# Decay tiles of a selective scan moved from SBUF to two PSUM banks

### What is the reference?

```python
# attention, per batch (4) and head (8): S = 512 positions
scores = jnp.einsum('bdsh,bdth->bdst', q, k) / SCALE
weights = jax.nn.softmax(scores, axis=-1)
feats = jnp.einsum('bdst,bdth->bdsh', weights, v)
x = layernorm(x + feats @ Wo + bo)
...
# selective scan: 512 channels, 16 states, 512 steps
def step(state, inp):
    d, b, c, u = inp
    dA = jnp.exp(d[..., None] * A)
    state = state * dA + (d * u)[..., None] * b[:, None, :]
    y = jnp.einsum('bdn,bn->bd', state, c)
    return (state, y)
```

### What was edited?

ScalarE writes each decay block into one of two PSUM banks, by the parity of the block, and the scan reads it from there. A bank is written again only when the scan that read it has ended. To make room, scores have two banks instead of three and transposes one instead of two: a score now waits for the exponential of the block two before it in the same bank, and a transpose for the copy of the one before. TensorE issues the next score after the slot's transposes and weighing, ScalarE computes the next decays at the end of its slot, after its task. The fourth output block uses other banks, and the output products wait for the last scan. The SBUF tile `decay` stays, as scratch of softplus.

```diff
-        ps_s = [... psum_tensor(f"p1_ps_s{i}", [P, 512], F32)) for i in range(3)]
-        ps_t = [... psum_tensor(f"p1_ps_t{i}", [P, 512], F32)) for i in range(2)]
+        ps_s = [... psum_tensor(f"p1_ps_s{i}", [P, 512], F32)) for i in range(2)]
+        ps_t = ctx.enter_context(nc.psum_tensor("p1_ps_t", [P, 512], F32))
         ps_o = ctx.enter_context(nc.psum_tensor("p1_ps_o", [P, 512], F32))
-        wo_bank = [*ps_s, ps_o]
+        ps_d = [... psum_tensor(f"p1_ps_d{i}", [P, 512], F32)) for i in range(2)]
+        wo_bank = [*ps_s, ps_d[0], ps_o]
...
                 def score(h, i):
-                    exp_ready.wait(pe, b, max(n - 2, 0))
+                    exp_ready.wait(pe, b, max(n - 1, 0))
...
                 def turn(h, j):
-                    probT_ready.wait(pe, b, max(n - 1, 0))
+                    probT_ready.wait(pe, b, n)
...
                 for s in range(SLOTS):
-                    if s + 1 < SN:
-                        score(*divmod(s + 1, ST))
                     if TURN <= s < SN + TURN:
                         turn(*divmod(s - TURN, ST))
                     p, j = divmod(s - WEIGH, 2 * ST)
                     if 0 <= p and j < ST:
                         weigh(p, j)
+                    if s + 1 < SN:
+                        score(*divmod(s + 1, ST))
...
                     if s in PARTIAL:
                         exp_ready.wait(pe, b, SN)
                         feats_ready.wait(pe, b, NPAIR - 1)
+                        scanned.wait(pe, b, NS * FT)
                         weigh_out(PARTIAL[s], range(NPAIR - 1))
...
                 def decays(slot):
                     n = slot // 2
-                    if n >= 2 and slot % 2 == 0:
-                        scanned.wait(act, b, FT * (n - 1))
-                    for e in ((2, 3) if slot % 2 == 0 else (0, 1)):
-                        decay_ready.inc(act.activation(decay[:, n % 2, e, :], dt[:, e, :], ACT.Exp, scale=a_neg[:, e, n:n + 1]))
+                    for k, e in enumerate((2, 3) if slot % 2 == 0 else (0, 1)):
+                        if slot:
+                            scanned.wait(act, b, 2 * slot + k - 1)
+                        decay_ready.inc(act.activation(ps_d[k][:, :], dt[:, e, :], ACT.Exp, scale=a_neg[:, e, n:n + 1]))
...
-                    if s + 1 < SN:
-                        decays(s + 1)
                     if plan is inner:
                         ...
                     if s in plan.tasks and plan.tasks[s][2] == "act":
                         task(b, plan, *plan.tasks[s][:2])
+                    if s + 1 < SN:
+                        decays(s + 1)
...
-                    scanned.inc(dve.tensor_tensor_scan(hbuf[:, n % 2, e, :], decay[:, n % 2, e, :], hbuf[:, n % 2, e, :],
+                    scanned.inc(dve.tensor_tensor_scan(hbuf[:, n % 2, e, :], ps_d[e % 2][:, :], hbuf[:, n % 2, e, :],
                                                        0.0, ALU.mult, ALU.add))
```

More of the change, by code:

```diff
@@ L176, in attention_and_scan @@
         pp = [ctx.enter_context(nc.psum_tensor(f"p1_pp{i}", [P, 512], F32)) for i in range(2)]
-        ps_s = [ctx.enter_context(nc.psum_tensor(f"p1_ps_s{i}", [P, 512], F32)) for i in range(3)]
-        ps_t = [ctx.enter_context(nc.psum_tensor(f"p1_ps_t{i}", [P, 512], F32)) for i in range(2)]
+        ps_s = [ctx.enter_context(nc.psum_tensor(f"p1_ps_s{i}", [P, 512], F32)) for i in range(2)]
+        ps_t = ctx.enter_context(nc.psum_tensor("p1_ps_t", [P, 512], F32))
         ps_o = ctx.enter_context(nc.psum_tensor("p1_ps_o", [P, 512], F32))
-        wo_bank = [*ps_s, ps_o]
+        ps_d = [ctx.enter_context(nc.psum_tensor(f"p1_ps_d{i}", [P, 512], F32)) for i in range(2)]
+        wo_bank = [*ps_s, ps_d[0], ps_o]
         weights_in = {w: sig(f"weights_in1_{w}") for w in ("scan", "qkv", "wo")}
@@ L364, in score @@
                     n = ST * h + i
-                    exp_ready.wait(pe, b, max(n - 2, 0))
+                    exp_ready.wait(pe, b, max(n - 1, 0))
                     if i == 0:
                         pp_free["act"].wait(pe, b, plan.count("k", p) if p else 0)
-                    scores_ready.inc(pe.matmul(ps_s[n % 3][:, :], qT[r:r + HD, p % 2, i * P:(i + 1) * P],
+                    scores_ready.inc(pe.matmul(ps_s[n % 2][:, :], qT[r:r + HD, p % 2, i * P:(i + 1) * P],
                                                kT[r:r + HD, p % 2, :], start=True, stop=True))
@@ L377, in turn @@
                     for i in range(ST):
-                        mm = pe.transpose(ps_t[n % 2][:, i * P:(i + 1) * P], prob[:, h % 2, i, j * P:(j + 1) * P], ident[:, :])
+                        mm = pe.transpose(ps_t[:, i * P:(i + 1) * P], prob[:, h % 2, i, j * P:(j + 1) * P], ident[:, :])
                     turned.inc(mm)
@@ L511, in exp_scores @@
                         turned.wait(act, b, ST * (h - 1))
-                    exp_ready.inc(act.activation(prob[:, h % 2, i, :], ps_s[n % 3][:, :], ACT.Exp,
+                    exp_ready.inc(act.activation(prob[:, h % 2, i, :], ps_s[n % 2][:, :], ACT.Exp,
                                                  bias=nmax[:, h % 2, i:i + 1], accum_out=rsum[:, h % 2, i:i + 1]))
@@ L523, in copy_turned @@
                         weighed.wait(act, b, ST * (h // 2 - 1) + j + 1)
-                    probT_ready.inc(act.activation(probT[:, h % 2, j, :], ps_t[n % 2][:, :], ACT.Copy))
+                    probT_ready.inc(act.activation(probT[:, h % 2, j, :], ps_t[:, :], ACT.Copy))
                 def decays(slot):
                     n = slot // 2
-                    if n >= 2 and slot % 2 == 0:
-                        scanned.wait(act, b, FT * (n - 1))
-                    for e in ((2, 3) if slot % 2 == 0 else (0, 1)):
-                        decay_ready.inc(act.activation(decay[:, n % 2, e, :], dt[:, e, :], ACT.Exp, scale=a_neg[:, e, n:n + 1]))
+                    for k, e in enumerate((2, 3) if slot % 2 == 0 else (0, 1)):
+                        if slot:
+                            scanned.wait(act, b, 2 * slot + k - 1)
+                        decay_ready.inc(act.activation(ps_d[k][:, :], dt[:, e, :], ACT.Exp, scale=a_neg[:, e, n:n + 1]))
                 def copy_feats(p):
@@ L644, in row_max @@
                     scores_ready.wait(dve, b, n + 1)
-                    max_ready.inc(dve.tensor_reduce(nmax[:, h % 2, i:i + 1], ps_s[n % 3][:, :], AX.X, ALU.max, negate=True))
+                    max_ready.inc(dve.tensor_reduce(nmax[:, h % 2, i:i + 1], ps_s[n % 2][:, :], AX.X, ALU.max, negate=True))
                 def invert_sums(h):
```

### Where does the old version spend its time?

How to read it: one execution, slowest core, us unless ns; L and a number is a source line. 1 busy time by engine, 2 the same in 40 slices (tenths; PEclk the granted TensorE clock), 3 DMA queues, 4 the chain that set the end, 5 groups by cost and what they waited for, 6 DMA issues and landing times. The chain is left out here.

```text
span 2794.3 us, 24739 instructions
## 1 busy us (share of the span) xinstructions
PE 2099.7 (75%) x7084; PEld 1094.0 (39%) x7085; DVE 1756.5 (63%) x2388; ACT 999.3 (36%) x2162; POOL 931.5 (33%) x378
## 2 busy tenths in 40 slices
PE   5566656656665556446999999999999985699990
PEld 2222222222222222223555455455545545466650
DVE  4999989998999899963544455345435433211116
ACT  4344334443344444322434245334424433111110
POOL 1566545662566366622110211121022103111105
PEclk8777867767776767667999999999999995799995
DMA  4111031102111111006000100000000008511215
GB/s 152 33 31 47 0 91 27 48 9 76 30 38 31 45 49 34 23 4 218 1 1 1 47 1 1 17 30 1 1 30 1 1 15 296 184 64 64 68 53 188
DMA packets 76665, 143.05 MB, mean 51 GB/s; under 512 B 7920, under 2 KB 18288, under 8 KB 76544
## 3 DMA queue, kind: packets, MB, share of 16 engines
q1 hardware_dynamic: 66560, 114.40, 12.5%
q0 software_dynamic: 5760, 18.88, 2.3%
q10 hardware_dynamic: 4224, 8.39, 0.8%
HBM read 114.12 MB, written 27.53 MB: 51 GB/s over the span
## 5 line engine op out<-in xcount | busy, mean ns | idle before, releaser
L773 POOL TENSOR_TENSOR p_hbuf<-p_hbuf,p_bc 128x2048 f32<-128x2048 f32 x64 | 406.4, 6350 | 390.9 <-DVE p_hbuf L668 390.9
L668 DVE TENSOR_TENSOR_SCAN p_hbuf<-p_decay,p_hbuf 128x512 f32<-128x512 f32 x256 | 437.6, 1749 | 7.4 <-ACT p_decay L532 3.6
L1252 DVE TENSOR_REDUCE p_nmax<-p_ps_s 128x1 f32<-128x128 f32 (+3 forms) x256 | 125.1, 489 | 388.7 <-PE p_ps_s L1060 388.3
L1311 POOL TENSOR_TENSOR p_roped<-p_part,p_cross 128x512 f32<-128x512 f32 x80 | 101.2, 1265 | 693.3 <-DVE p_part L1225 693.3
L378 PE MATMUL p_ps_t<-p_ident_sb,p_prob 128*128 128x128 f32 x512 | 107.6, 348 | 268.6 <-ACT p_prob L517 252.0
L659 DVE TENSOR_TENSOR p_hbuf<-p_dtu,p_bc 128x1024 f32<-128x1024 f32 x64 | 294.4, 4601 | 3.5 <-POOL p_dtu L756 3.5
L368 PE MATMUL p_ps_s<-p_kT,p_qT 64*128 64x512 f32 x256 | 180.4, 797 | 149.7 <-ACT p_prob L512 149.7
L1160 ACT ACTIVATE p_probT<-p_ps_t 128x512 f32<-128x512 f32 (+3 forms) x256 | 113.1, 442 | 391.1 <-PE p_ps_t L1068 390.5
L1033 PE MATMUL p_pp<-p_o_w,p_aT 128*128 128x512 f32 x512 | 231.3, 598 | 3.0 <-ACT p_aT L1166 3.0
L995 PE MATMUL p_pp<-p_q_w,p_hT 128*128 128x512 f32 x512 | 232.3, 600 | 0.7 <-ACT p_kT L1116 0.7
L378 PEld LDWEIGHTS p_ps_t<-p_ident_sb,p_prob 128*128 128x128 f32 x512 | 71.5, 174 | 384.3 <-issue 304.5
(11 more groups left out here) (214 smaller groups left out, 3697.7 us busy)
## 6 DMA issues: line engine op xcount, KB each, us to landing
p_bc<-bc_rows SPq DMA_DIRECT2D x64, 512.0 KB, 4.8
expert_rows<-p_hbuf SPq DMA_DIRECT2D x40, 256.0 KB, 2.0
p_wg_sb<-in_wgT SPq DMA_DIRECT2D x8, 704.0 KB, 10.7
p_wu_sb<-in_wuT SPq DMA_DIRECT2D x8, 704.0 KB, 10.5
p_xT_sb<-in_xT SPq DMA_DIRECT2D x4, 1024.0 KB, 5.4
p_xtok<-in_x SPq DMA_DIRECT2D x4, 1024.0 KB, 5.4
x<-p_xtok ACTq DMA_DIRECT2D x4, 1024.0 KB, 5.8
p_hn<-x SPq DMA_DIRECT2D x4, 1024.0 KB, 7.8
```

What stands on the lines that cost most here:

```text
L668: scanned.inc(dve.tensor_tensor_scan(hbuf[:, n % 2, e, :], decay[:, n % 2, e, :], hbuf[:, n % 2, e, :], 0.0, ALU.mult, ALU.add))
L773: hc_ready.inc(pool.tensor_tensor(hbuf[:, n % 2], hbuf[:, n % 2], bc[:, n % 4, 1:2, :].to_broadcast([P, FT, S]), ALU.mult))
```

### How fast was the old version?

| | |
|---|---|
| median of 3 runs | 2790.28 us (2788.9 to 2796.51) |
| span of the profiled execution | 2794.3 us |
| PE busy | 2099.7 us (75%) |
| VectorE (DVE) busy | 1756.5 us (63%) |
| ScalarE (ACT) busy | 999.3 us (36%) |
| GpSimd (POOL) busy | 931.5 us (33%) |

### What was expected?

The prediction took VectorE to bound the first part, partly by waiting for GpSimd. From 2790 us it took off 131 us for the scans and added 13 us for handshake and drain: 2672 us, range 2640 to 2725 us.

### Did it help?

The kernel now needs 4.1% less time.

| | before | after |
|---|---|---|
| median | 2790.98 us (2788.9 to 2796.51, 4 runs) | 2678.29 us (2675.92 to 2680.37, 4 runs) |
| ratio | | 0.9589, 95% interval 0.9576 to 0.9603 |
| span of the profiled execution | 2794.3 us | 2677.5 us |
| VectorE busy | 1756.5 us (63%) | 1629.6 us (61%) |
| TensorE busy | 2099.7 us (75%) | 2130.2 us (80%) |

What follows compares the result with a forecast made beforehand.

Steps and rivals of the forecast that it cites:

- VectorE sets the pace of the first part: First part of the kernel: VectorE, nine tenths busy in nearly every loop slice, is the bound, partly waiting for GpSimd.
- GpSimd did not become the bound: First part: GpSimd's product ends at about the time the earlier scans would, so GpSimd does not bound at once.
- A gain of 131 us: VectorE's scans: with decays in PSUM each pair gains 2.05 us beside GpSimd, 131 us over 64 states.
- 5 us for the decays' handshake: ScalarE's decays: waiting for the scan two before is hidden except where q or k tasks hold ScalarE; costs 5 us.
- 8 us for the drain of the four batches: Batch ends: one transpose bank and outputs waiting for the last scan cost some 2 us per batch, 8 us.
- The strongest counter case: Scans: still blocked by GpSimd, ScalarE's 0.66 us exposed 128 times, 84 us, so 2875 us; slower given 0.04.

### Why was the prediction right, and where its terms were off?

**The main cause.** The kernel fell from 2790.98 to 2678.29 us because a scan that reads its decays from PSUM no longer waits while GpSimd multiplies in SBUF. With only the decays' place put back to SBUF, and every new wait, bank and order kept, it took 2791.12 us, 0.9996 of the kernel before (0.9984 to 1.0008), and the mean scan went from 1207 ns back to 1750 ns. The wait lasted as long as GpSimd's instruction: with GpSimd's half of the product dt*u*B cut to one block of two in the kernel before, the pair of scans went from 4.37 to 3.22 us and the kernel to 2726.83 us; cut in the same way in the kernel after, the pair stayed at 2.34 us. The Trainium skill (SBUF — State Buffer, "Who interferes with whom") says that a VectorE instruction with two SBUF inputs contends with a GpSimd instruction that reads SBUF, and one with at most one SBUF input, outside its modes with two ports, does not. These runs agree, for the scan, with 4.37 against 2.34 us.

**VectorE sets the pace of the first part: right.** What VectorE's time lost there, the kernel lost. The same instruction of the second part, ScalarE's L1126 (L1128 after), starts at 1347.14 us before and at 1233.00 after, 114.1 us earlier of the 116.8 us by which the profiled spans differ. VectorE's groups in the first part, busy and idle together, sum to 113.7 us less: scans 139.1 us less busy, VectorE's own half of dt*u*B (L659, L661 after) 3.6 us less, idle time ahead of the outputs' addition (L706, L708 after) 9.6 us less; against that 15.7 us more in the scaling of the softmax weights by their inverse sums (L652, L654 after), 11.8 us more idle ahead of the scans, 6.2 us more ahead of softplus, 4.2 us more ahead of row maxima, and 0.7 us in others. GpSimd did not become the bound, as had been said: with its product cut to half in the kernel after, the kernel took 2668.17 us, 10 us less, and a typical state, from one multiplication by C to the next, stayed at 12.8 us. The last 2.7 us lie in the second part, which the change doesn't touch; no run was made on them. Two of the groups in the kernel before:

```profile
L652 DVE TENSOR_SCALAR p_prob<-p_prob,p_rinv 128x512 f32<-128x512 f32 x32 | 31.8, 993 | 1.1
...
L706 DVE TENSOR_TENSOR p_xtok<-p_xtok,p_ps_s 128x512 f32<-128x512 f32 x12 | 8.2, 684 | 21.1 <-PE p_ps_s L396 21.0
```

**A gain of 131 us, 2.05 us for one pair of scans in each of 64 states: right in kind, too small.** The scans' rows fell by 139.1 us. In the trace of the kernel before 61 of 128 pairs are long: 57 of 4.3 to 4.4 us, about 2.0 us too much each, and four, one in each batch, of 8.54 us, 6.2 us too much. The sum had 64 equal pairs and not those four long ones. In them GpSimd adds a bias to the tokens (L771) right behind its product, and the second scan of the pair stood still as well. Rows of the kernel before:

```profile
593.20 8.54 DVE L668 TENSOR_TENSOR_SCAN p_hbuf<-p_decay,p_hbuf 128x512 f32<-128x512 f32 x2
595.26 5.40 POOL L771 TENSOR_TENSOR p_xtok<-p_xtok,p_bo_row 128x2048 f32<-128x2048 f32 x1
...
601.85 0.49 DVE L652 TENSOR_SCALAR p_prob<-p_prob,p_rinv 128x512 f32<-128x512 f32 x1
```

**What was missing: the wait moved on.** The sum had no term for another instruction of VectorE that comes under GpSimd's work once the scans do not. The same state in the kernel after:

```profile
537.12 3.32 POOL L767 TENSOR_TENSOR p_hbuf<-p_dtu,p_bc 128x1024 f32<-128x1024 f32 x1
...
538.34 2.34 DVE L670 TENSOR_TENSOR_SCAN p_hbuf<-p_ps_d,p_hbuf 128x512 f32<-128x512 f32 x2
...
540.40 4.52 POOL L773 TENSOR_TENSOR p_xtok<-p_xtok,p_bo_row 128x2048 f32<-128x2048 f32 x1
...
540.79 4.42 DVE L654 TENSOR_SCALAR p_prob<-p_prob,p_rinv 128x512 f32<-128x512 f32 x1
```

The scans get past GpSimd, and VectorE reaches L654, the scaling of a block by the inverse sums, while the bias addition (L773 here) runs. This row took 4.42 us, and 0.49 us at 601.85 in the kernel before, where GpSimd is idle. It happened four times, once in each batch: the 15.7 us that the sum did not have. Four others of the 32 rows had been long already before the change, 4.5 us each, under GpSimd's multiplication by C, and are so after it. L654 has one tensor input, in SBUF, and yet it waited. The Trainium skill (SBUF — State Buffer, "Who interferes with whom") counts `tensor_scalar` among the operations that can run in a mode with both ports and then contend; the rows agree with that, with 4.42 us under GpSimd, and alone 0.49 us for 512 elements, where the addition L610 over as many took 0.68 us.

**5 us for the decays' handshake (each decay waits for the scan two before it): less than half of what it was.** The idle time ahead of the scans rose by 11.8 us, from 7.4 to 19.2 us. The prediction took all 7.4 us for waits for decays; only 3.6 us of them were, and these rose to 15.2 us. They came in ten waits, and most come from tasks (projections that ScalarE copies), as had been said: with the decays issued ahead of the task only 3.5 us of the 15.2 were left. One of them, in which ScalarE waits 7.17 us for a projection of queries, copies it, and only then makes the decays:

```profile
626.30 5.08 PE L353 MATMUL p_pp<-p_xT_sb,p_wq_sb 128*128 128x512 f32 x8
...
628.52 2.34 DVE L670 TENSOR_TENSOR_SCAN p_hbuf<-p_ps_d,p_hbuf 128x512 f32<-128x512 f32 x2
...
631.42 0.69 ACT L470 ACTIVATE p_qT<-p_pp,p_cols 128x512 f32<-128x512 f32 x1 [7.17 <-PE p_pp L353]
632.01 1.29 ACT L534 ACTIVATE p_ps_d<-p_dt,p_a_neg 128x512 f32<-128x512 f32 x2
632.72 2.34 DVE L670 TENSOR_TENSOR_SCAN p_hbuf<-p_ps_d,p_hbuf 128x512 f32<-128x512 f32 x2 [1.28 <-ACT p_ps_d L534]
```

Elsewhere the round trip is hidden: in the pair of scans at 499.05 us of the kernel after, ScalarE wrote one next decay at 500.31 while the second scan ran, and the other at 501.42 beside the row maximum. With the decays issued ahead of the task the idle time ahead of the scans fell by 11.9 us and the kernel took 2671.93 us, but the row maxima waited 9.8 us longer.

**8 us for the drain of the four batches: wrong.** VectorE did wait 6.2 us longer ahead of softplus, but its wait for the outputs shrank by 9.6 us; the ends of the batches came out 3.4 us shorter in all, not 8 us longer. With the decays back in SBUF under the new waits, order and banks both differences from the kernel before were there too, 4.4 us longer and 9.3 us shorter, so they belong to the new order and banks and not to the place of the decays. Why the outputs came earlier was not followed up.

The terms of the sum were thus mis-sized: 131 us gained and 13 us paid gave 118 us; VectorE's rows give 139.1 us gained in the scans and 25.4 us lost net in all the rest. Errors of 8 and 12 us lay on opposite sides, and the forecast of 2672 us, 6 us from the measured time, owes something to that.

**The strongest counter case, scans still held by GpSimd and 84 us of exposed handshake, 2875 us: both halves fell.** The scans were not held, and the idle time ahead of them grew by 11.8 us, not 84 us. Even with the scans held, when the decays lay in SBUF under the new waits, the time was 2791 us.

### What carries over to other kernels?

Where VectorE and GpSimd work side by side, look for rows of one form with two durations, and for the end of a GpSimd row a fixed time before the end of the long one; here 61 of 128 pairs showed it, and the mean of 1749 ns hid it. One operand moved to PSUM took the scan out of GpSimd's way here, a pair going from 4.37 to 2.34 us; it needs banks to spare. Then ask which VectorE instruction now comes under GpSimd's work in its place, and price it, and look for the rows that still wait: VectorE's half of the product dt*u*B (L661 after), with both operands in SBUF, took 4.9 us in the median of 64 and 1.2 us at its shortest, and most of its time lies under GpSimd's multiplication by C.

### What did the runs show of the hardware that was not expected?

- A VectorE scaling of 128x512 by one column, with one tensor input in SBUF, waited for GpSimd (4.42 us against 0.49 us), while a scan with one input in PSUM and one in SBUF did not (1207 ns in the mean, 1225 ns at most).
- GpSimd can be the one that waits: its multiplication over 128x2048 took 6.47 us at 504.29 us in the kernel after, where it began beside VectorE's addition L679, and 4.50 us in the first full state of a batch, at 622.91 us, where no such addition ran.
- ScalarE's exponentials of the decays over 128x512 took 0.69 us in the median into PSUM, 0.71 us into SBUF in the kernel before and 0.72 us with the decays put back there.
